# One exponential and one unmasked row maximum over two PSUM banks that lie side by side

### What does this kernel compute?

```python
def ffn(x, weight, bias):                 # 512 -> 512
    scale = jnp.mean(jnp.abs(weight))
    w_t = jnp.clip(jnp.round(weight / (scale + 1e-10)), -1.0, 1.0)
    return jnp.einsum('bsi,oi->bso', x, w_t * scale) + bias

def attn(x, Wqkv, bqkv, Wo, bo):
    k, q, v = split(x @ Wqkv + bqkv)      # the first third is called k
    scores = jnp.einsum('bsnh,btnh->bnst', k, q) / math.sqrt(32)
    scores = jnp.triu(scores) + -10000.0 * jnp.tril(ones, k=-1)
    p = jax.nn.softmax(scores, axis=2)
    return jnp.einsum('bnkq,bknh->bqnh', p, v).reshape(b, s, 512) @ Wo + bo

x = x + 0.5 * ffn(layernorm(x), weight, bias)
x = x + attn(layernorm(x), Wqkv, bqkv, Wo, bo)
x = x + 0.5 * ffn(layernorm(x), weight, bias)
```

### What was edited?

The eight banks become one tensor of eight times 512 columns. `pairs` walks over the four heads of a use and puts two together where the bank of the second has the next number. The exponentials and the unmasked maxima then take one instruction for such a pair, which counts its semaphore up by 2 at its end; a head without a neighbour keeps an instruction of its own. The four heads start at any of the six banks of the ring: from bank 0, 1, 2 or 4 they make two pairs, from bank 3 a pair and two single heads, from bank 5 a single head, a pair and a single head. The masked maxima stay one head at a time.

```diff
--- before.py
+++ after.py
@@ -346,7 +346,8 @@
         wscr = nc.dram_tensor("weight_scratch", [len(WEIGHTS), P, 2, CW], F32, kind="Internal").ap()
         xscr = nc.dram_tensor("residual_scratch", [B, S, D], F32, kind="Internal").ap()
 
-        bank = [ctx.enter_context(nc.psum_tensor(f"bank{n}", [P, CW], F32)) for n in range(8)]
+        banks = ctx.enter_context(nc.psum_tensor("banks", [P, 8, CW], F32))
+        bank = [banks[:, n, :] for n in range(8)]
         accv, accs = bank[6], bank[7]
 
         ring_full, ring_free, v_done = sem("ring_full"), sem("ring_free"), sem("v_done")
@@ -382,7 +383,16 @@
             return BANKS.freed[u] + i + 1
 
         def psum(u, i=0):
-            return bank[BANKS.of[u][i]][:, :]
+            return bank[BANKS.of[u][i]]
+
+        def pairs(u):
+
+            runs, h = [], 0
+            while h < 4:
+                n = 2 if h < 3 and BANKS.of[u][h + 1] == BANKS.of[u][h] + 1 else 1
+                runs.append((h, n, banks[:, BANKS.of[u][h]:BANKS.of[u][h] + n, :]))
+                h += n
+            return runs
 
         def split(u):
             return SPLIT[u] + 1
@@ -731,11 +741,13 @@
                 _, b, g, qb, kc = u
                 c, r = qb // QPC, qb % QPC
                 dve.wait_ge(ring_full, full(u))
+                if kc < c:
+                    for h, m, of in pairs(u):
+                        at = 4 * h + r
+                        nc.vector.tensor_reduce(mst[:, 1, at:at + 4 * m - 3:4], of, AX, ALU.max).then_inc(ring_free, m)
+                    return
                 for h in range(4):
                     at = 4 * h + r
-                    if kc < c:
-                        nc.vector.tensor_reduce(mst[:, 1, at:at + 1], psum(u, h), AX, ALU.max).then_inc(ring_free, 1)
-                        continue
                     n = P * (r + 1)
                     turn = REDUCED[u, h]
                     if turn >= 2:
...
@@ -890,9 +902,9 @@
             def exponentials(b, n):
                 off = step_of(n % STEPS)[2]
                 at = step(b, n)
-                for h in range(4):
-                    nc.scalar.activation(prob[:, at % 2, h, off:CW], psum(("S", b, n), h)[:, off:CW], ACT.Exp, scale=SCALE)\
-                        .then_inc(s_exp, 1)
+                for h, m, of in pairs(("S", b, n)):
+                    nc.scalar.activation(prob[:, at % 2, h:h + m, off:CW], of[:, :, off:CW], ACT.Exp, scale=SCALE)\
+                        .then_inc(s_exp, m)
 
             def evacuated(u):
                 if u in SPLIT:
```

More of the change, by code:

```diff
@@ L862, in evacuate_values @@
                 act.wait_ge(value_done, step(b, n // 2 * STEPS + (QPC, STEPS)[n % 2]))
-                nc.scalar.activation(chunk(b, n), accv[:, :], ACT.Identity).then_inc(accv_free, 1)
+                nc.scalar.activation(chunk(b, n), accv, ACT.Identity).then_inc(accv_free, 1)
             def evacuate_sums(b, n):
@@ L869, in evacuate_sums @@
                     act.wait_ge(norm_done, at)
-                nc.scalar.activation(rec[:, :], accs[:, :], ACT.Identity).then_inc(acc_free, 1)
+                nc.scalar.activation(rec[:, :], accs, ACT.Identity).then_inc(acc_free, 1)
             def high_weights(n):
```

### What did one profiled run look like?

One profiled execution on the slowest core, in us unless ns is written; L12 is line 12 of the kernel. 1 busy time (PEld: TensorE's weight loads), 2 busy tenths in 40 slices (PEclk: granted clock), 3 DMA queues, 4 the chain that ended last, 5 costly groups with the idle time before them and its releaser, 6 DMA issues.

```text
span 1338.0 us, 27193 instructions
## 1 busy us (share of the span) xinstructions
PE 1265.3 (95%) x10938; PEld 765.0 (57%) x10938; DVE 827.4 (62%) x2048; ACT 496.3 (37%) x1139; POOL 346.7 (26%) x492
## 2 busy tenths in 40 slices
PE   4699999999999999999999999999999999999887
PEld 3565554556655565665655565665655665554455
DVE  6764455598535657688535666689644666655444
ACT  1212433334434334333433434333343433344431
POOL 4711120244001322245101322335201232200233
PEclk9887999999999999999999999999999999999898
DMA  7421201021003011321102102321001101100110
GB/s 235 150 96 49 88 33 57 11 86 42 33 2 123 22 33 57 103 96 41 41 2 95 50 10 72 112 80 49 33 18 64 65 25 58 40 10 10 41 48 32
DMA packets 40685, 77.26 MB, mean 58 GB/s; under 512 B 5232, under 2 KB 10352, under 8 KB 40560
## 3 DMA queue, kind: packets, MB, share of 16 engines
q1 hardware_dynamic: 40560, 75.52, 16.8%
HBM read 49.81 MB, written 25.17 MB: 56 GB/s over the span
## 4 chain that ended last, share of the span: by engine, by line
PE 79%; DVE 12%; ACT 3%; issue 2%; POOL 2%; DMA 1%; SPq 0%; DVEq 0%; ACTq 0%; POOLq 0%
PE bank L962 28%; PE bank L1044 12%; PE bank L1066 9%; PE bank L1022 9%; PE bank L1077 8%; PE bank L987 6%; DVE mst L737 3%; PE bank L1050 3%; PE bank L979 3%; DVE junk L743 2%; DVE st L697 1%; ACT prob L894 1%; DVE hn L708 1%; DVE kT L716 1%; ACT kT L831 1%
## 5 line engine op out<-in xcount | busy, mean ns | idle before, releaser
L894 ACT ACTIVATE prob<-bank 128x512 f32<-128x512 f32 (+3 forms) x768 | 314.8, 497 | 569.9 <-PE bank L1050 569.9
L743 DVE CUSTOM_DVE_ANT_0 junk<-bank,mask 128x384 bf16<-128x384 f32 (+3 forms) x512 | 219.5, 483 | 56.2 <-PE bank L1022 56.1
L1044 PE MATMUL bank<-qT,kT 32*128 32x512 f32 (+2 forms) x2304 | 216.5, 386 | 5.5 <-DVE mst L737 5.0
L648 POOL TENSOR_SCALAR_AFFINE_SELECT prob<-prob 128x512 f32<-128x512 f32 x128 | 81.4, 636 | 514.0 <-ACT prob L894 514.0
L1044 PEld LDWEIGHTS bank<-qT,kT 32*128 32x128 f32 x2304 | 119.6, 183 | 156.8 <-issue 78.5
L737 DVE TENSOR_REDUCE mst<-bank 128x1 f32<-128x512 f32 x256 | 158.8, 683 | 70.2 <-PE bank L1022 70.0
L1022 PE MATMUL bank<-kT,qT 32*128 32x512 f32 (+2 forms) x2304 | 184.8, 382 | 12.2 <-ACT prob L894 5.5
L962 PE MATMUL bank<-hT,wqk 128*128 128x512 f32 x768 | 196.2, 405 | 0.0
L962 PEld LDWEIGHTS bank<-hT,wqk 128*128 128x128 f32 x768 | 142.2, 191 | 42.1 <-issue 7.4
L1077 PE MATMUL bank<-prob,ones 128*32 128x512 f32 (+3 forms) x1536 | 159.6, 487 | 0.0
L1022 PEld LDWEIGHTS bank<-kT,qT 32*128 32x128 f32 x2304 | 103.1, 184 | 91.1 <-issue 49.1
(11 more groups left out here) (76 smaller groups left out, 1145.6 us busy)
## 6 DMA issues: line engine op xcount, KB each, us to landing
wqk<-weight_scratch SPq DMA_DIRECT2D x30, 512.0 KB, 3.3
wvo<-weight_scratch SPq DMA_DIRECT2D x20, 512.0 KB, 5.9
xt<-in_L_attn_x_dram SPq DMA_DIRECT2D x32, 256.0 KB, 3.4
residual_scratch<-xt SPq DMA_DIRECT2D x32, 256.0 KB, 2.0
xt<-residual_scratch SPq DMA_DIRECT2D x32, 256.0 KB, 3.3
out_dram<-xt SPq DMA_DIRECT2D x32, 256.0 KB, 2.0
o<-in_L_attn_Wqkv_dram SPq DMA_DIRECT2D x12, 256.0 KB, 4.6
weight_scratch<-o SPq DMA_DIRECT2D x6, 512.0 KB, 3.1
```

What stands on the lines that cost most here:

```text
L648: nc.gpsimd.affine_select(out=part, in_=part, compare_op=ALU.is_ge, fill=0.0, base=0, pattern=[[0, 4], [1, P]], channel_multiplier=-1).the ...
L743: nc.vector.tensor_tensor_reduce(junk[:, turn % 2, 0:n], psum(u, h)[:, 0:n], mask[:, CW - n:CW], 1.0, -3e38, ALU.add, ALU.max, mst[:, 2 * ...
L894: nc.scalar.activation(prob[:, at % 2, h, off:CW], psum(("S", b, n), h)[:, off:CW], ACT.Exp, scale=SCALE)\
L1044: nc.tensor.matmul(psum(u, h)[:, off:CW], kT[g % 2][row, x, P * kb:P * kb + P], qT[g % 2][row, y, CW * c + off:CW * c + CW], start=(term = ...
```

### How long did it take before?

| | |
|---|---|
| time, median of 3 runs | 1338.87 us (1337.48 to 1341.75) |
| time of the profiled execution | 1339.69 us, span 1338.0 us, mean granted TensorE clock 0.979 |
| TensorE busy | 1265.3 us, 95% of the span |
| VectorE busy | 827.4 us, 62%, 2048 instructions |
| ScalarE busy | 496.3 us, 37%, 1139 instructions |
| GpSimd busy | 346.7 us, 26% |
| chain that ended last | PE 79%, DVE 12%, ACT 3%, issue 2%, POOL 2%, DMA 1% |

### What happened to the run time?

Slower: a run takes 1.2% more time than it did.

The changed kernel takes 1354.56 us, median of 4 runs (1352.27 to 1357.57), against 1338.17 us (1337.04 to 1341.75) of the kernel before on the same chip: a ratio of 1.0118, 95% interval 1.0097 to 1.014. It is slower by 16 us; 1337.3 us with a range of 1330 to 1345 had been predicted.

The account below looks back on a forecast made before the run. TensorE, 95% busy, was taken to bound the kernel. A 2.7 us gain from merging, less 2 us in wrapped steps and little for late exponentials, was summed as about 1.5 us gained: 1337.3 us, range 1330 to 1345.

Parts of the forecast that it names:

- TensorE sets the end and little of what the other engines save arrives: Whole kernel: TensorE is 95% busy with 79% of the chain of waits; unmasked maxima have 3%, exponentials 1%.
- Merging two saves 0.06 us on either engine, 2.7 us at the end: Exponentials and unmasked maxima: four end 0.12 us sooner with two pairs; over 22 steps on the chain, 2.7 us gained.
- A pair of maxima 0 and 1 costs nothing: Next step's scores: their last two heads take these two banks almost at once, so late release costs nothing.
- A pair of maxima 1 and 2, where the ring wraps, hurts in six steps, 2 us: Wrapped steps: maximum 1, paired with 2, frees its bank 0.5 us late; six steps hurt, 2 us lost.
- Nothing else comes late among the maxima: Unmasked maxima: only banks of maxima 0 and 1 were followed to their next taker; no cost was set for others.
- Late exponentials hurt only where two transposes and a feed-forward product follow: After the scores: that product would start 0.3 us late, mostly taken up as row maxima wait for VectorE's hT anyway.
- The sum: a gain of about 1.5 us: Whole kernel: savings less late releases, a gain of about 1.5 us; faster by over 0.3% 0.26, within 0.52, slower 0.22.
- The strongest case for slower: 15 steps with the feed-forward product and all wrapped steps: late releases reach TensorE fully, 5 + 5 us less 2, 1347 us.

### Why was the prediction wrong?

The main cause: an instruction over two PSUM banks gives the first bank back only when it ends, and TensorE, which is the bottleneck and takes the banks in turn, was already waiting for these banks, or came to them within half a microsecond. With every instruction kept single but its semaphore count given only for both banks together, the kernel took 1356.93 us, 1.22% more than before, as slow as the change itself (1354.56 us, 1.18% more). With only maxima 0 and 1 merged, whose banks TensorE takes one right behind the other, the ratio was 0.9999 (0.9987 to 1.0011). So neither the instruction over two banks nor the one tensor that holds them costs anything; the waits for banks that come free late do. By the steps laid side by side these waits are some 9 of the 16 us. Most of the rest came with a lower granted clock of TensorE, and that the waits brought this on is not shown.

Point by point:

- **TensorE sets the end and little of what the other engines save arrives.** Right. ScalarE was busy 18.7 us less (496.3 to 477.6) and VectorE 7.3 us less (827.4 to 820.1), and the kernel was 16 us slower.
- **Merging two saves 0.06 us on either engine, 2.7 us at the end.** Right for the instruction: four exponentials of 512 columns went from 2.07 us to 1.94 us as two instructions, four maxima from 2.48 to 2.35 us. The 2.7 us at the end are not shown. 17 steps became shorter by more than 0.06 us, by 2.25 us together, but 0.64 us of that, in two steps, came as well with nothing merged and the banks released in pairs. The Trainium skill, "ScalarE: Activation LUTs", section "What ACT_TABLE_LOAD costs", puts an activation without pointer operands at 186 ns and 0.833 ns a column, an estimate of 1.04 us for 1024 columns; the trace agrees, with 1.023 us.
- **A pair of maxima 0 and 1 costs nothing.** Right: with this pair alone the time did not change, and in such a step the stretch from the scores to the first product with the row maxima went from 1.81 to 1.75 us.
- **A pair of maxima 1 and 2, where the ring wraps, hurts in six steps, 2 us.** The mechanism was right, the size was half: 10 steps have it, 8 lose 0.44 to 0.54 us, 3.8 us together. In these eight the fourth head of the next scores, which takes the bank of maximum 1, starts 0.51 to 0.54 us later.
- **Nothing else comes late among the maxima.** This is the step that failed, by omission. The sum asked who takes the banks of maxima 0 and 1, and not who takes 2 and 3. In a ring of six, the next four banks go to the next step's scores (the last two of these are the banks of maxima 0 and 1), and the fifth, into the bank of maximum 2, is the first projection, transpose or output product of the next step, right behind the scores. With only the maxima merged, 40 of the 43 steps behind such a pair (in the other three the clock changed) lost 3.5 us together, 13 of them 0.2 to 0.5 us each, about as much as the wrapped ones (4.0 us); that kernel took 1347.68 us, 1.0077 times the time of before over all its runs (1.0047 to 1.0107).
- **Late exponentials hurt only where two transposes and a feed-forward product follow, and the wait for VectorE's hT, which the row maxima behind it need, takes it up.** The part that was looked at was right, though 0.3 us had been expected as the delay: where that product started 0.87 us after the first exponential (622.87 to 623.74 us) in place of 0.73 us, the step was still 0.13 us shorter, and with only the exponentials merged it was as long as before. The part left out were the steps with nothing, or only the short transpose of the maxima, between scores and maxima. There TensorE's wait for the first exponential went from 0.42 to 0.91 us. With only the exponentials merged the kernel took 1343.24 us, 1.0026 times the time of before (1.0013 to 1.004).
- **The sum: a gain of about 1.5 us.** It does not follow from its terms: 2.7 us gained less 2 us lost is 0.7 us. The slip of 0.8 us is small beside the 16 us that were measured.
- **The clock.** It was not in the sum at all. Five steps of the changed kernel lost 7.2 us together in its profile, waits of the same kinds among it, each with the granted clock at its lower level, 1.2 GHz, for a longer part than before; in one, right behind a wait of 0.70 us, twelve projection products took 4.59 us for 3.02. The mean granted clock was 0.974 to 0.976 in the four runs of the change, and 0.978 on average in 20 runs of the kernel before. A share of 0.003 of 1353 us, about 4 us, is so much of the loss as an estimate. The Trainium skill, "TensorE: Matmul & The Clock Gate", section "What's actually happening", has the clock follow how busy TensorE has lately been; the falls behind longer waits agree with it. Where it falls changes from run to run, though: with single instructions and paired release the same wait, 0.76 us, left the clock up and the products at 3.02 us. And with only maxima 0 and 1 merged it fell near 1200 us, behind a wait of 0.42 us that was 0.43 us before, and that step took 2.9 us longer. That the waits brought the clock down is read from where it fell; no run here isolates it. What they cost without it is shown: with single instructions and paired release one run had a mean granted clock of 0.981, as high as any run of the kernel before, and took 1352.61 us, where the kernel before took 1338.3 to 1339.9 us at that clock.

The strongest case for slower that had been named, all late releases in full, came to 1347 us. Even that was too low, as it had neither the banks of maxima 2 and 3 nor the clock.

### What carries over to other kernels?

Before you merge two instructions that read different banks or buffers, list for each buffer who takes it next and how long after; an engine off the critical path that gives its buffers back one by one is worth more to the bottleneck than one that is 0.06 us faster and gives them back in pairs. Merge only where the next taker wants both at the same moment, and walk the ring through all its positions and over the step's end, as one of the two costly pairs here was one whose bank goes to the first product behind the next step's scores. To tell late release from a slow instruction, keep the instructions and move only the semaphore counts.

### What did the runs show of the hardware?

- Reading two neighbouring banks in one instruction is as fast as reading them one by one, on both engines: 1.023 us for 1024 columns on ScalarE and 1.219 us on VectorE, against 0.605 + 0.488 us and 0.683 + 0.60 us for two instructions in a row. The Trainium skill, "PSUM — Partial Sum Buffer", section "Engine vs sequencer instructions", says that a count attached to an engine's instruction fires when that instruction completes. The trace agrees: in the changed kernel the instruction over maxima 1 and 2 of a wrapped step ends at 563.83 us, and TensorE, which waits for the bank of maximum 1, goes on at 563.88.
- An idle row is not a cost. With only maxima 0 and 1 merged, the waits of TensorE's scores for the merged maxima read 8.8 us in 13 waits and for the single ones 1.0 us in 6, against 5.0 us in 31 before, at the same time for the kernel: one long wait had taken the place of two short ones with a product between them. The interval from one step to the next told the truth.

```profile
PE banks L1060 <- DVE mst L747: 8.8, 13, 0.7
...
PE banks L1060 <- DVE mst L751: 1.0, 6, 0.2
```
